# First tokens projected in halves, first stacks copied per projection for four heads, two value projections moved ahead of unit 0, constant products ahead of all

## The chip, the cores and the metric

The kernel runs on 1 core of one Trainium2 chip. The metric is the device time of one execution in microseconds, from three runs of each kernel, of which the median counts.

## The reference

One transformer layer over x of shape 2 x 1024 x 512, 16 heads of 32 features each. Differential attention: two softmaxes with their own query and key projections, the second subtracted with a weight per head, then one value product. After it a normalisation, a gated feed-forward network with weights quantised to three values, and a second normalisation.

```python
q1, k1, q2, k2, v = (heads(x @ w.T) for w in (q1_w, k1_w, q2_w, k2_w, v_w))
attn1 = softmax(q1 @ k1.T / sqrt(32)); attn2 = softmax(q2 @ k2.T / sqrt(32))
out = ((attn1 - lam * attn2) @ v) @ o_w.T
x = layernorm(x + out)
x = layernorm(x + (silu(x @ ternary(w1).T) * (x @ ternary(w3).T)) @ ternary(w2).T)
```

## The kernel before

Attention is cut into 256 units. A unit is one head, 128 queries and 1024 keys, for both softmaxes (a = 0 and a = 1). Sixteen units make a step: four heads (a group, G) times four query tiles. A step works from stacks in SBUF: k_st and q_st hold, for each of the four heads and each a, three slots of 32 partitions with the high and low parts of keys and queries (hi, hi, lo against hi, lo, hi), so that one product over 96 partitions gives float32 scores. The parts come from a projection job, which writes its output to DRAM (qk_parts), and from there the DMA queue copies them into the stacks.

In unit u, TensorE makes the scores of both a (L425), transposes the blended weights of unit u - 3 (L438) and does half of a side job behind each; VectorE takes the row maximum (L788), ScalarE the exponential (L621), VectorE the coefficient, GpSimd blends both maps (L1055, L1058), and ScalarE takes the transposed weights out of PSUM (L629). A side slot s lies behind unit s: its first half is issued in unit s behind a = 1, its second in unit s + 1 behind a = 0. Every fourth slot from 7 on is the value product of four units (L469). The others hold, in this order, the projection jobs (L412) of batch 0, from slot 45 on those of batch 1 (`FIRST_X1_SLOT`), and from 106 on the output projection and the feed-forward tiles. `projection_plan` writes the order of the jobs and their slots; `projection_times` derives from it when each weight is loaded and split.

A projection job (b, g, m, tb) is matrix m (0 q1, 1 k1, 2 q2, 3 k2, 4 v) of group g for 512 tokens tb of batch b. For m < 4 it is 12 products of 128 x 512: x_hi by w_hi, x_hi by w_lo, x_lo by w_hi over four chunks of 128 features. x and w are split by ScalarE (hi: `split_x_hi`, `split_w_hi`) and VectorE or GpSimd (lo: `split_x_lo`, `split_w_lo`). A value job is 32 float32 products of 128 x 128. ScalarE then takes the high part out of PSUM (`take_hi`, L654), VectorE the low one (`take_lo`, L825), into one of two output buffers, and the SP queue stores both parts (`store_job`, L1136). `take_hi` of job p waits until the stores of job p - 2 have landed.

Before unit 0 there is a head: `HEAD_JOBS` = 6 projection jobs, k1 for both token halves, q1 for the first, k2 for both, q2 for the first. SP holds one queue of instructions in program order and issues every DMA of the kernel from it: weights and x, stores of jobs 0 to 2, the stacks of a = 0 for heads 0 and 1, stores of jobs 3 to 5, and then the other six pairs of stack copies. `load_first_stack(a, h)` issues six DMAs, three of 64 KB (q) and three of 128 KB (k) (L1155). TensorE's queue is: the six jobs, scores (0, a = 0), scores (0, a = 1), half of job 6, and so on. ScalarE splits weight 5 in unit 1, ahead of the exponentials of unit 2, and waits there for its load. In later steps `load_stack` loads one head for both a with six DMAs of 128 and 256 KB (L1167), three units ahead of its first use.

## Time and profile before

| what | value |
|---|---|
| time, median of 3 runs | 1320.73 us (1320.25 to 1321.1) |
| time of the profiled execution | 1322.97 us |
| its span | 1321.2 us |
| TensorE clock, mean of the span | 0.972 |
| DMA rate, mean of the span | 144 GB/s |

The profile shows one execution. Its span runs from the first instruction to the last; what lies around it is 1.8 us. Engines are PE (TensorE products), PEld (its weight loads), DVE (VectorE), ACT (ScalarE), POOL (GpSimd) and SP. Busy times of different engines overlap and don't add up to the span. Positions such as 44.05 us are counted from the start of the span.

### The profile page before, as it was taken

The page shows a single profiled execution, that of the slowest core. Times are in us where ns is not written, and L with a number is a line of the kernel's source. Part 1 is how long each engine was busy: PE and PEld are TensorE (multiplying, and loading weights), DVE is VectorE, ACT ScalarE, POOL GpSimd, SP SyncE. Part 2 cuts the span into 40 slices and gives each one's busy share as a digit, 9 for nine tenths or more (in the row PEclk, how much of TensorE's full clock was granted, in tenths as well). Part 3 has the DMA queues.
Part 4 walks back from the last instruction along what each step waited for, and adds up shares of the span by engine and source line. Part 5 has one row for each costly group of instructions (what it writes and reads, how often), then busy time and mean ns, then how long its engine had stood idle before and what let it go on. Part 6 is the DMA issues. An engine that isn't in the chain of part 4 may idle for free.

```text
span 1321.2 us, 30429 instructions
## 1 busy us (share of the span) xinstructions
PE 1203.1 (91%) x11410; PEld 946.4 (72%) x11410; DVE 999.6 (76%) x1855; ACT 1014.8 (77%) x2007; POOL 976.9 (74%) x649
## 2 busy tenths in 40 slices
PE   6599899989989989888999999999999999999798
PEld 4488787878767767756777777777777777777543
DVE  2388787877878868767788888888888888888433
ACT  3387777776778878878888989889889889899231
POOL 2387777766878878888788888888888888888122
PEclk9799999989989999988999999999999999999899
DMA  5759869494595875937161717171626253430300
GB/s 187 216 172 245 252 173 249 148 271 134 180 262 159 227 230 174 269 126 178 34 161 49 184 33 177 48 160 60 145 61 145 73 141 93 102 84 30 100 1 33
DMA packets 133347, 190.51 MB, mean 144 GB/s; under 512 B 14544, under 2 KB 74960, under 8 KB 132816
## 3 DMA queue, kind: packets, MB, share of 16 engines
q1 hardware_dynamic: 133200, 188.55, 52.3%
q8 instruction: 92, 1.51, 0.5%
q14 instruction: 55, 0.45, 0.1%
HBM read 133.83 MB, written 54.66 MB: 143 GB/s over the span
## 4 chain that ended last, share of the span: by engine, by line
PE 23%; DVE 10%; issue 8%; ACT 7%; DMA 3%; SPq 2%; POOL 0%; ACTq 0%; POOLq 0%; DVEq 0%
DVE nmax L788 5%; PE psum L469 5%; PE psum L425 4%; PE psum L519 4%; PE psum L573 3%; PE psum L438 3%; ACT mixT L629 3%; DMA k_st<-qk_parts 3%; ACT e L621 2%; PE psum L494 2%; SPq L1167 2%; PE psum L583 1%; DVE f_half_gate L869 1%; DVE psum L872 1%; ACT f_th L676 1%
## 5 line engine op out<-in xcount | busy, mean ns | idle before, releaser
L788 DVE TENSOR_REDUCE nmax<-psum 128x1 f32<-128x1024 f32 x512 | 623.7, 1218 | 140.5 <-PE psum L425 138.3
L621 ACT ACTIVATE e<-psum,nmax 128x1024 f32<-128x1024 f32 x512 | 573.9, 1121 | 196.6 <-DVE nmax L788 192.4
L1058 POOL TENSOR_TENSOR e<-e 128x1024 f32<-128x1024 f32 x254 | 604.1, 2378 | 21.2
L1055 POOL TENSOR_SCALAR e<-e,coef 128x1024 f32<-128x1024 f32 x254 | 285.3, 1123 | 220.9 <-DVE coef L799 220.0
L425 PE MATMUL psum<-k_st,q_st 96*128 96x512 f32 x1024 | 368.4, 441 | 63.5 <-DMA k_st<-qk_parts 31.6
L438 PE MATMUL psum<-ident,e 128*128 128x128 f32 x2048 | 314.8, 276 | 0.6 <-ACT mixT L629 0.6
L438 PEld LDWEIGHTS psum<-ident,e 128*128 128x128 f32 x2048 | 250.2, 142 | 84.5 <-issue 23.5
L629 ACT ACTIVATE mixT<-psum 128x512 f32<-128x512 f32 x512 | 307.0, 600 | 4.8 <-PE psum L438 4.8
L425 PEld LDWEIGHTS psum<-k_st,q_st 96*128 96x128 f32 x1024 | 168.2, 192 | 118.4 <-ACT e L621 39.2
L469 PE MATMUL psum<-mixT,v_st 128*32 128x128 f32 x4096 | 125.3, 274 | 3.6 <-DMA v_st<-v_rows 1.2
L469 PEld LDWEIGHTS psum<-mixT,v_st 128*32 128x32 f32 x4096 | 108.1, 110 | 16.4 <-issue 8.3
L506 PE MATMUL psum<-f_y_hi,f_w 128*128 128x128 f16 x1056 | 103.0, 220 | 16.2 <-DVE o_lo L837 11.1
L621 ACT ACTIVATION_READ_ACCUMULATOR e<-psum,nmax 128x1 f32 x512 | 104.3, 204 | 0.0
L506 PE MATMUL psum<-f_y_lo,f_w 128*128 128x128 f16 x1056 | 102.5, 220 | 0.0
L412 PE MATMUL psum<-p_x_hi,p_w_hi 128*128 128x512 f32 x256 | 77.7, 424 | 16.9 <-ACT p_x_hi L636 9.3
L506 PEld LDWEIGHTS psum<-f_y_hi,f_w 128*128 128x128 f16 x1056 | 71.8, 98 | 28.5 <-DVE o_lo L837 13.7
L412 PE MATMUL psum<-p_x_hi,p_w_lo 128*128 128x512 f32 x256 | 87.6, 428 | 0.0
L412 PE MATMUL psum<-p_x_lo,p_w_hi 128*128 128x512 f32 x256 | 72.6, 407 | 0.0
L412 PE MATMUL psum<-p_w_raw,p_x_raw 128*128 128x128 f32 x512 | 67.4, 288 | 3.8 <-DVE o_lo L837 3.8
L506 PEld LDWEIGHTS psum<-f_y_lo,f_w 128*128 128x128 f16 x1056 | 70.5, 98 | 0.0
L412 PEld LDWEIGHTS psum<-p_w_raw,p_x_raw 128*128 128x128 f32 x512 | 64.6, 204 | 4.8 <-DVE o_lo L837 4.2
L825 DVE SCALAR_TENSOR_TENSOR p_out_lo<-psum,p_out_hi 128x512 fp32r<-128x512 f32 x64 | 44.0, 688 | 30.6 <-ACT p_out_hi L654 30.5
(105 smaller groups left out, 1251.9 us busy)
## 6 DMA issues: line engine op xcount, KB each, us to landing
k_st<-qk_parts SPq DMA_DIRECT2D x180, 256.0 KB, 6.5
q_st<-qk_parts SPq DMA_DIRECT2D x180, 128.0 KB, 4.9
q_raw<-in_wff SPq DMA_DIRECT2D x48, 352.0 KB, 3.9
qk_parts<-p_out_lo SPq DMA_DIRECT2D x64, 256.0 KB, 3.2
qk_parts<-p_out_hi SPq DMA_DIRECT2D x64, 256.0 KB, 3.6
p_w_raw<-in_w SPq DMA_DIRECT2D x40, 256.0 KB, 4.1
v_st<-v_rows SPq DMA_DIRECT2D x16, 512.0 KB, 4.0
w_ternary<-q_tern SPq DMA_DIRECT2D x24, 176.0 KB, 4.4
```

The source lines that it names most:

```text
L412: last = nc.tensor.matmul(dst, stationary, moving, start=start, stop=stop)
L425: last = nc.tensor.matmul(score_bank[a][:, kb, :], q_st[:, h, a, q * P:(q + 1) * P], k_st[:, h, a, kb * 512:(kb + 1) * 512], start=True, s ...
L438: last = nc.tensor.transpose(flip_bank[t][:, c * P:(c + 1) * P], e[:, n % E_RING, 0, (4 * t + c) * P:(4 * t + c + 1) * P], ident[:])
L469: last = nc.tensor.matmul(pv_bank[h * DH:(h + 1) * DH, :], v_st[:, c, h * DH:(h + 1) * DH], mixT[:, (G * qn + h) % T_RING, c, :], start=c ...
L506: last = nc.tensor.matmul(side_bank(s)[:, m * 256 + f * P:m * 256 + (f + 1) * P], ffn.w13[:, m, c, (2 * g + f) * P:(2 * g + f + 1) * P], y ...
L519: last = nc.tensor.matmul(side_bank(s), gp[:, f, :], ffn.w2[:, f, :], start=f == 0 and gp is ffn.g_hi, stop=f == FC - 1 and gp is ffn.g_lo)
L621: nc.scalar.activation(e[:, n % E_RING, a, :], score_bank[a].rearrange("p b k -> p (b k)"), ACT.Exp, bias=nmax[:, a, n % 2:n % 2 + 1], acc ...
L629: nc.scalar.activation(mixT[:, n % T_RING, 4 * t:4 * t + 4, :], flip_bank[t].rearrange("p (c q) -> p c q", q=P), ACT.Copy).then_inc(evacua ...
L788: nc.vector.tensor_reduce(nmax[:, a, n % 2:n % 2 + 1], score_bank[a], axis=AX.XY, op=ALU.max, negate=True).then_inc(maxed[a], 1)
L825: nc.vector.scalar_tensor_tensor(proj.out_lo[:, p % 2, :], bank, SCORE_SCALE if m % 2 == 0 else 1.0, proj.out_hi[:, p % 2, :].bitcast(F32) ...
L1055: nc.gpsimd.tensor_scalar(e[:, n % E_RING, 1, :], e[:, n % E_RING, 1, :], coef[:, n % SUMS:n % SUMS + 1], 1.0, ALU.mult, ALU.mult).then_in ...
L1058: nc.gpsimd.tensor_tensor(e[:, n % E_RING, 0, :], e[:, n % E_RING, 0, :], e[:, n % E_RING, 1, :], ALU.add).then_inc(blended_pool, 1)
```

## The change

The first x is loaded in halves: 512 tokens of each chunk first (four DMAs of 256 KB), the other 512 tokens behind weights 1 and 2 (two DMAs of 512 KB). Both halves are split separately. The head jobs come in the order k1, q1, k2 for the first tokens, k1, k2 for the second, q2 for the first, and then both value jobs (HEAD_JOBS is 8), so that batch 0 takes up slots 0 to 40 (before 0 to 42), and batch 1 slots 44 to 96 (before 45 to 97). The stacks of step 0 are copied per projection job: behind the store of job p + 1, three DMAs of 256 KB copy job p for all four heads, each into 32 partitions. A score waits for three jobs' copies of its a. ScalarE splits weights 1, 2 and the second half of x around the first jobs, and weight 5 in unit 0. Before the first job TensorE makes 12 products of the matrix `ones` by itself, into a PSUM bank that nobody reads. The rest is renumbering of waits.

```diff
@@ -44,8 +44,10 @@
 PERIOD = 12
-HEAD_JOBS = 6
-FIRST_X1_SLOT = 45
+HEAD_JOBS = 8
+FIRST_X1_SLOT = 43
+X_PARTS = (KC, KC + 2, 2 * KC + 2)
+WARM = 12
 TILE0 = 112
@@ -63,11 +65,14 @@
     for b in range(B):
+        head = [(0, 0, m, tb) for m, tb in ((1, 0), (0, 0), (3, 0), (1, 1), (3, 1), (2, 0), (4, 0), (4, 1), (0, 1), (2, 1))]
         order = [(m, tb) for m, tb in ((1, 0), (1, 1), (0, 0), (3, 0), (3, 1), (2, 0), (4, 0), (4, 1), (0, 1), (2, 1))]
-        if b:
+        if b == 0:
+            jobs += head
+        else:
             jobs += [(b, g, 4, tb) for g in range(NG) for tb in range(2)]
             order = [(m, tb) for m in (1, 0, 3, 2) for tb in range(2)]
-        jobs += [(b, g, m, tb) for g in range(NG) for m, tb in order]
+        jobs += [(b, g, m, tb) for g in range(1 - b, NG) for m, tb in order]
     slots, s = [None] * HEAD_JOBS, 0
@@ -296,11 +301,12 @@
     o_lo_ok = sem("a_o_lo_ok")
-    stack0_in = [sem(f"a_stack0_in{h}") for h in range(G)]
+    stack0_in = [sem(f"a_stack0_in{a}") for a in range(2)]
     lam_in = sem("a_lam_in")
...
     x_in = [sem(f"p_x_in{c}") for c in range(KC)]
+    x_late_in = [sem(f"p_x_late_in{k}") for k in range(2)]
     x_hi_ok = sem("p_x_hi_ok")
@@ -396,18 +402,20 @@
                 if p:
-                    pe.wait_ge(x_hi_ok, KC * (b + 1))
+                    pe.wait_ge(x_hi_ok, X_PARTS[2 if b else tb])
             else:
...
                     pe.wait_ge(s, 16 * (b + 1))
+                for s in x_late_in:
+                    pe.wait_ge(s, 16)
         for k in range(part_ * n, part_ * n + n):
...
             if m < MATS and k == 2 * KC:
-                pe.wait_ge(x_lo_ok, KC * (b + 1))
+                pe.wait_ge(x_lo_ok, X_PARTS[2 if b else tb])
             dst, stationary, moving, start, stop = products[k]
@@ -415,10 +423,10 @@
         i, q, h = n // STEP, n // G % QT, n % G
-        if i == 0 and q == 0 and a == 0:
-            pe.wait_ge(stack0_in[h], 96)
-        elif q == 0 and a == (i == 0):
-            pe.wait_ge(stack_in[h], 96 * (i + 1))
+        if n == 0:
+            pe.wait_ge(stack0_in[a], 144)
+        elif i and q == 0 and a == 0:
+            pe.wait_ge(stack_in[h], 96 * i)
         if n:
@@ -587,6 +595,8 @@
         pe.wait_ge(const_ok, 3)
+        for k in range(WARM):
+            nc.tensor.matmul(psum[:, 0, 0:P], ones[:], ones[:], start=True, stop=True)
         for p in range(HEAD_JOBS):
@@ -629,10 +639,15 @@
-    def split_x_hi(act, b, c):
-        act.wait_ge(x_in[c], 16 * (b + 1))
-        if b:
-            act.wait_ge(product, JOBS_OF_B0)
+    def split_first_x_hi(act, tb, c):
+
+        act.wait_ge(x_late_in[c // 2] if tb else x_in[c], 16)
+        piece = (slice(None), slice(c, c + 1 + tb), slice(tb * 512, (tb + 1) * 512))
+        nc.scalar.activation(proj.x_hi[piece], proj.x_raw[piece], ACT.Copy).then_inc(x_hi_ok, 1)
+
+    def split_x_hi(act, c):
+        act.wait_ge(x_in[c], 32)
+        act.wait_ge(product, JOBS_OF_B0)
         nc.scalar.activation(proj.x_hi[:, c, :], proj.x_raw[:, c, :], ACT.Copy).then_inc(x_hi_ok, 1)
@@ -740,14 +755,16 @@
         for c in range(KC):
-            split_x_hi(act, 0, c)
+            split_first_x_hi(act, 0, c)
         split_w_hi(act, 1)
+        split_w_hi(act, 2)
+        split_first_x_hi(act, 1, 0)
         for p in range(HEAD_JOBS):
+            if p == 3:
+                split_w_hi(act, 3)
             take_hi(act, p, psum[:, 4 + p % 4, :])
             if p == 0:
-                split_w_hi(act, 2)
-            if p == 1:
-                split_w_hi(act, 3)
+                split_first_x_hi(act, 1, 2)
         for u in range(END):
@@ -811,8 +828,13 @@
-    def split_x_lo(dve, b, c):
-        dve.wait_ge(x_hi_ok, KC * b + c + 1)
+    def split_first_x_lo(dve, tb, c):
+        piece = (slice(None), slice(c, c + 1 + tb), slice(tb * 512, (tb + 1) * 512))
+        dve.wait_ge(x_hi_ok, KC + c // 2 + 1 if tb else c + 1)
+        nc.vector.tensor_tensor(proj.x_lo[piece], proj.x_raw[piece], proj.x_hi[piece].bitcast(F32), ALU.subtract).then_inc(x_lo_ok, 1)
+
+    def split_x_lo(dve, c):
+        dve.wait_ge(x_hi_ok, X_PARTS[1] + c + 1)
         nc.vector.tensor_tensor(proj.x_lo[:, c, :], proj.x_raw[:, c, :], proj.x_hi[:, c, :].bitcast(F32),
@@ -1015,8 +1037,10 @@
         for c in range(KC):
-            split_x_lo(dve, 0, c)
+            split_first_x_lo(dve, 0, c)
         for p in range(HEAD_JOBS):
+            if p in (1, 2):
+                split_first_x_lo(dve, 1, 2 * (p - 1))
             take_lo(dve, p, psum[:, 4 + p % 4, :])
@@ -1121,12 +1145,20 @@
-    def load_x(sp, b):
-        if b:
-            sp.wait_ge(product, W_LAST[W_LIST.index((0, NG - 1, MATS))] + 1)
-            sp.wait_ge(x_lo_ok, KC)
+    def load_first_x(sp, tb):
+        if tb == 0:
+            for c in range(KC):
+                sp.dma_start(proj.x_raw[:, c, 0:512], xT[0, c * P:(c + 1) * P, 0:512]).then_inc(x_in[c], 16)
+        else:
+            for k in range(2):
+                sp.dma_start(proj.x_raw[:, 2 * k:2 * k + 2, 512:S],
+                             xT[0, 2 * k * P:(2 * k + 2) * P, 512:S].rearrange("(c p) t -> p c t", p=P)).then_inc(x_late_in[k], 16)
+
+    def load_x(sp):
+        sp.wait_ge(product, W_LAST[W_LIST.index((0, NG - 1, MATS))] + 1)
+        sp.wait_ge(x_lo_ok, X_PARTS[1])
         for c in range(KC):
-            sp.dma_start(proj.x_raw[:, c, :], xT[b, c * P:(c + 1) * P, :]).then_inc(x_in[c], 16)
+            sp.dma_start(proj.x_raw[:, c, :], xT[1, c * P:(c + 1) * P, :]).then_inc(x_in[c], 16)
@@ -1145,15 +1177,16 @@
-    def load_first_stack(sp, a, h):
-
-        for r in range(2):
-            sp.wait_ge(stored[r], 32 * len(range(r, 3 * a + 3, 2)))
-        done = stack_in[h] if a else stack0_in[h]
-        for stack, kind, parts, tokens in ((q_st, 0, (0, 0, 1), slice(0, QB)), (k_st, 1, (0, 1, 0), slice(0, S))):
-            for slot, lo in enumerate(parts):
-                sp.dma_start(stack[slot * DH:(slot + 1) * DH, h, a, :].bitcast(F32),
-                             qk[0, 2 * a + kind, lo, h * DH:(h + 1) * DH, tokens]).then_inc(done, 16)
+    def load_first_stack(sp, p):
+
+        _, _, m, tb = JOBS[p]
+        a, kind = m // 2, m % 2
+        stack, parts = ((q_st, (0, 0, 1)), (k_st, (0, 1, 0)))[kind]
+        tokens = slice(tb * 512, (tb + 1) * 512)
+        sp.wait_ge(stored[p % 2], 32 * (p // 2 + 1))
+        for slot, lo in enumerate(parts):
+            sp.dma_start(stack[slot * DH:(slot + 1) * DH, :, a, tokens].bitcast(F32),
+                         qk[0, m, lo, 0:P, tokens].rearrange("(h d) t -> d h t", h=G)).then_inc(stack0_in[a], 16)
@@ -1242,23 +1275,17 @@
         load_w(sp, 0)
-        load_x(sp, 0)
+        load_first_x(sp, 0)
         load_w(sp, 1)
         load_w(sp, 2)
+        load_first_x(sp, 1)
         sp.dma_start(lam_raw[:], lam.partition_broadcast(P)).then_inc(lam_in, 16)
...
         load_w(sp, 4)
-        for p in range(3):
+        for p in range(HEAD_JOBS):
             store_job(sp, p)
-        load_first_stack(sp, 0, 0)
-        load_first_stack(sp, 0, 1)
-        for p in range(3, HEAD_JOBS):
-            store_job(sp, p)
-        load_first_stack(sp, 1, 0)
-        load_first_stack(sp, 1, 1)
-        for h in range(2, G):
-            for a in range(2):
-                load_first_stack(sp, a, h)
+            if 1 <= p <= 6:
+                load_first_stack(sp, p - 1)
         for u in range(END):
@@ -1277,7 +1304,7 @@
             if u == X1_LOAD_AT:
-                load_x(sp, 1)
+                load_x(sp)
             for c in range(KC):
```

## Rows read from the trace of the kernel before

**Rows 1.** The page: span, and busy time, share and instructions of each engine.
```profile
span 1321.2 us, 30429 instructions
...
PE 1203.1 (91%) x11410; PEld 946.4 (72%) x11410; DVE 999.6 (76%) x1855; ACT 1014.8 (77%) x2007; POOL 976.9 (74%) x649
```

**Rows 2.** Windows of the opening: stretch and length, busy us (instructions), PEclk, DMA, GB/s.
```profile
0.00:31.20 31.20, 21.11 (x73) 15.80 (x73) 8.36 (x9) 10.69 (x14) 6.78 (x14) 1.00 0.54 184
31.20:44.05 12.85, 0.73 (x3) 0.29 (x3) 1.82 (x2) 1.80 (x3) 0.00 (x0) 0.64 0.66 213
44.05:61.60 17.55, 13.15 (x80) 12.03 (x81) 6.91 (x10) 5.73 (x11) 8.11 (x5) 0.88 0.74 216
```

**Rows 3.** Timeline, first two jobs: start, length, engine, line, operation [idle before].
```profile
5.25 1.06 ACT L636 ACTIVATE p_x_hi<-p_x_raw 128x1024 fp32r<-128x1024 f32 x1 [1.07 <-DMA p_x_raw<-in_xT]
...
6.45 0.77 PE L412 MATMUL psum<-p_x_hi,p_w_hi 128*128 128x512 f32 x1 [6.45 <-ACT p_x_hi L636]
...
11.61 0.79 PE L412 MATMUL psum<-p_x_hi,p_w_hi 128*128 128x512 f32 x1 [0.52 <-ACT p_x_hi L636]
...
13.91 1.91 PE L412 MATMUL psum<-p_x_lo,p_w_hi 128*128 128x512 f32 x4
...
15.86 0.60 ACT L654 ACTIVATE p_out_hi<-psum 128x512 fp32r<-128x512 f32 x1 [3.78 <-PE psum L412]
...
17.20 0.33 SPq L1136 DMA_DIRECT2D qk_parts<-p_out_lo  x1
...
18.41 1.07 PE L412 MATMUL psum<-p_x_lo,p_w_hi 128*128 128x512 f32 x4
```

**Rows 4.** Timeline from the first score to unit 4.
```profile
31.19 0.73 PE L425 MATMUL psum<-k_st,q_st 96*128 96x512 f32 x2 [0.83 <-DMA k_st<-qk_parts]
...
31.78 0.42 SPq L1136 DMA_DIRECT2D qk_parts<-p_out_lo  x1
...
35.15 0.60 ACT L654 ACTIVATE p_out_hi<-psum 128x512 fp32r<-128x512 f32 x1 [6.87 <-DMA qk_parts<-p_out_hi]
...
39.25 1.25 SPq L1155 DMA_DIRECT2D q_st<-qk_parts  x3
...
44.05 1.22 PE L425 MATMUL psum<-k_st,q_st 96*128 96x512 f32 x2 [12.12 <-DMA k_st<-qk_parts]
...
45.06 3.55 PE L412 MATMUL psum<-p_w_raw,p_x_raw 128*128 128x128 f32 x16
...
59.76 0.63 ACT L643 ACTIVATE p_w_hi<-p_w_raw 128x512 fp32r<-128x512 f32 x1 [5.93 <-DMA p_w_raw<-in_w]
...
67.87 0.63 PE L425 MATMUL psum<-k_st,q_st 96*128 96x512 f32 x2
...
69.80 1.12 ACT L621 ACTIVATE e<-psum,nmax 128x1024 f32<-128x1024 f32 x1 [0.60 <-DVE nmax L788]
```

**Rows 5.** Windows by what the DMA engines carried (columns as in rows 2).
```profile
6.00:8.00 2.00, 0.77 (x1) 0.29 (x1) 1.22 (x1) 0.41 (x2) 0.00 (x0) 1.00 1.00 381
18.00:19.50 1.50, 1.50 (x8) 1.27 (x7) 0.00 (x0) 0.00 (x0) 0.34 (x1) 1.00 0.93 350
...
49.00:57.00 8.00, 8.00 (x61) 7.34 (x59) 5.59 (x9) 2.69 (x5) 5.21 (x4) 1.00 0.73 209
117.00:119.50 2.50, 2.50 (x16) 2.15 (x16) 1.57 (x3) 1.77 (x5) 2.42 (x2) 1.00 1.02 220
123.00:127.00 4.00, 4.00 (x79) 3.49 (x74) 3.67 (x8) 2.58 (x6) 3.63 (x2) 1.00 1.03 215
125.50:126.00 0.50, 0.50 (x6) 0.50 (x5) 0.49 (x1) 0.00 (x0) 0.50 (x1) 1.00 1.02 179
```

**Rows 6.** Windows of L621 alone: stretch and length, ACT busy (instructions), PEclk, DMA, GB/s.
```profile
126.77:152.00 25.23, 9.66 (x16) 0.93 1.00 284
152.03:190.20 38.17, 19.35 (x32) 1.00 0.61 184
557.64:567.87 10.23, 7.28 (x12) 1.00 0.99 401
```

More of the change, by code:

```diff
@@ L766, in scalar_program @@
                 for c in range(2):
-                    split_x_hi(act, 1, 2 * (u - FIRST_X1_SLOT + 1) + c)
+                    split_x_hi(act, 2 * (u - FIRST_X1_SLOT + 1) + c)
             for c in range(KC):
@@ L1005, in between_halves @@
         if FIRST_X1_SLOT < u <= FIRST_X1_SLOT + KC:
-            split_x_lo(dve, 1, u - 1 - FIRST_X1_SLOT)
+            split_x_lo(dve, u - 1 - FIRST_X1_SLOT)
         for c in range(KC):
```

## The prediction

> **What bounds the kernel now.** I read the page first. TensorE is busy for 91% of the span, no other engine above 77% [rows 1], but that is an average over a long main loop and an opening that differs from it, and the change touches mainly the opening. So next the windows of the opening: TensorE does 21.1 us of work in the first 31.2, then 0.7 us in the 12.85 us up to 44.05, then 13.2 in the next 17.55 [rows 2]. The timeline says what is late in each. Product 0 waits for the halves of x one by one: its fourth operand comes at 11.61, and it ends at 13.91 + 1.91 = 15.82 [rows 3]. Later, scores (0, a = 0) start at 31.19 and scores (0, a = 1) at 44.05, after 12.1 us of waiting for k_st. Behind that is SP: it issues two heads of stacks first, the store of job 3 only at 31.78, so the take of job 5 waits until 35.15, and the stacks of a = 1 are issued at 39.25. Then ScalarE waits 5.9 us for weight 5, whose load stands behind all 48 stack copies, until 59.76. The exponential of unit 4 starts at 69.80 [rows 4]. From there on a unit with a projection in its slot takes 38.17 / 8 = 4.77 us, and one with an empty slot 10.23 / 3 = 3.41 us [rows 6]. I use 69.80 as the mark: what the change gains before it is the head, what it gains behind it is the slots.
>
> **Halves of x.** At 5.25 a weight and one 512 KB chunk had landed, 0.79 MB. The fourth half is there at 1.31 MB, and 0.52 MB more at 381 GB/s [rows 5] is 1.4 us: 6.65. Its split, 512 wide, takes 0.60 as the 512 wide take does [rows 3]: 7.25. From the fourth operand to the end of product 0 were 15.82 - 11.61 = 4.2 us, so product 0 ends at 11.45, 4.4 us earlier. The splits of the second half (1.06 us each, twice on ScalarE, as much on VectorE) lie beside products 0 to 2 and are wanted only by job 3; nothing is charged.
>
> **Constant products.** 12 products of 128 x 128 in float32 cost 3.55 / 16 = 0.22 us each at the lower clock [rows 4], 2.7 us in all, in the time up to 6.45 in which TensorE stands idle [rows 3]; they are done before the first half of x is split at about 5, so they cost nothing. Their use would be the clock. A group of four products takes 1.91 us in product 0 and 1.07 in product 1 [rows 3], which is 1.2 GHz against 2.4. If the clock rose at once, products 0 and 1 would together gain about 2.5 us; if the pause before the real products undoes it, 0. There is a pause and the first four come singly, so I take 0.8. Product 1 took about 3.7 us after product 0, partly at the lower clock: it ends at 11.45 + 3.7 - 0.8 = 14.3.
>
> **The chain of DMAs.** From here I see the DMA engines as the bound. The store of job 1 is issued 1.38 us after its product (17.20 - 15.82, rows 3), at 15.7, both parts by 16.5; stack copy 0 follows and its data starts 0.8 later, as the store of 17.20 did in the window from 18.0 [rows 3, 5]: 17.3. Each further job puts a store of 524 KB and a stack copy of 786 KB (three of 256 KB) on the same queue, against 2.7 us of TensorE. A store runs at 350 to 381 GB/s: 1.4 us. For the stack copy the nearest row is a stretch with little else than stack loads in the later steps: 220 and 215 GB/s with the DMA engines busy all the time [rows 5], against 381 for x into 128 partitions. That is 3.6 us for each copy. Order on SP: store p + 1, copy p. Up to the last copy needed: six copies 21.6, stores 2 to 5 with 5.6, one value store 0.7: 27.9 us, data done at 45.2. A store of 256 KB landed 2.3 us after its issue, about 0.6 after its data, so scores (0, a = 1) can start at about 45.8. That is 1.7 us later than the 44.05 of now. All eight products are done by about 33, so TensorE waits here as it does now, and the clock falls as it does now (0.64 over the wait, rows 2).
>
> The Trainium skill bears on this price: "SBUF — State Buffer", section "Door 1: The DMA port swizzle", says that a transfer into 32 partitions reaches only half of SBUF's DMA ports, 218 GB/s at most. The trace agrees for the big stack loads (215 to 220), and it speaks against the hope from the head's small ones, at 209 GB/s with engines only 0.73 busy [rows 5]; by the page's figure a copy is 3.6 us, the same sum.
>
> **From there to unit 4.** Scores (0, a = 1) at the lower clock take 1.2 us and the first half of job 8 2.8 (six times 1.91 / 4, rows 3); then units 1 and 2 without transposes, 2 x 0.63 for the scores and 2.8 for two halves of jobs, 4.1 us each, and unit 3 with transposes, about 4.7: scores (4, a = 0) 16.9 us later. From 67.87 to 69.80 are 1.9 us more [rows 4]. So the mark falls at 45.8 + 18.8 = 64.6, 5.2 us earlier. What is gone of the 25.75 us that lie there now (44.05 to 69.80) is the wait for weight 5: its load is issued behind the last store, at about 40, and lands near 47.5, while ScalarE wants it near 49.5. The cover is 2 us; if the load is later than that, each us costs one, with the exponentials of unit 1 queued behind the split and TensorE behind them. GpSimd splits it behind the first blend, near 57, and job 10 wants it then; a us may be lost there.
>
> **Slots.** Two projection slots fewer in the loop: 2 x (4.77 - 3.41) = 2.7 us [rows 6]. Against it stands the first reload of the stacks: four units took 25.23 us there instead of 19.1, DMA busy all the time [rows 6]. Slots 12 and 13 held value jobs (256 KB stored) and now hold key and query jobs (512 KB): 0.52 MB more, 1.5 us. Net 1.2, between -2 (the stall also moves at later reloads) and 2.7.
>
> **Sum.** 5.2 + 1.2 = 6.4 us. The profiled execution (1322.97, span 1321.2) becomes 1316.6 with a span of 1314.8; it lies 2.2 us above the median of the runs, 1320.73, so the time shown is 1314.3; I give 1314.
>
> **Rivals.**
> A. The copies run faster than the rows of the reload. For it: 209 GB/s at 0.73 busy is 286 GB/s when full [rows 5], 2.75 us for a copy, six times 0.85 us less: 1309. Against it: those were small copies with pauses that SP's issue set, and this queue is never empty. Chance 0.22.
> B. They run slower, or the reload takes the rest. The worst half microsecond has 179 GB/s [rows 5]: 4.4 us a copy, 4.7 us lost, 1319. That is no measurable change. Chance 0.13.
> C. Slower than before: the new copies are made of 2 KB pieces, where most of the reload's key copies have 4 KB pieces. If a piece into a crowded partition costs a fixed time, a copy costs more than its bytes. The gain is gone when a copy takes 3.6 + 6.4 / 6 = 4.7 us (167 GB/s); at 150 GB/s it is 5.2, and the time 1324. For it: nothing has been seen of 256 KB copies in 2 KB pieces. Against it: the reload's query copies have such pieces, and their stretches show no less than 179. Chance 0.11.
> D. The changed opening does nothing, since TensorE's 91% is what counts: the time would be 1320. Against it: the 12.85 us with 0.7 of work [rows 2]. Chance 0.04, counted with B.
> The forecast has 0.50.
>
> **The numbers.** Likeliest 1314; range 1305 to 1320: A with a net slot gain of 2.7 and the clock's 1.7 on top reaches 1305, B stands at 1319. A measurement here tells 0.2%, 2.6 us, from no change, so faster means under 1318.1. The forecast case gives most of its 0.50 to faster, A all, B a third: faster 0.75, within 0.2% 0.15, slower 0.10.
>
> **What would show it.** Product 0 ends near 11.5 (9.5 if the constant products bring the clock up). Stack copies leave the DMA engines full from about 17 to 45 with 215 to 260 GB/s; scores (0, a = 1) start near 46 behind k_st or q_st. No wait of ScalarE for weight 5 longer than 1 us. The exponential of unit 4 near 64.6, and units 20 to 28 as before. Wrong it would be if TensorE were the last one before scores (0, a = 1), if that score came before 41 (A) or behind 50 (C), or if the distance between unit 4 and the end moved by more than 4 us.

## The result

| kernel | median of the runs | ratio to the kernel before (95%) | span of the profiled execution | exponential of unit 4 | units 4 to 255 |
|---|---|---|---|---|---|
| before | 1320.8 us (4 runs) | | 1321.2 us | 69.80 us | 1149.8 us |
| changed | 1308.65 us (4 runs, 1305.67 to 1309.47) | 0.9906 (0.9881 to 0.993) | 1307.5 us | 65.13 us | 1140.0 us |

The change makes the kernel 12 us faster. 1314 was forecast, with a range of 1305 to 1320. The last two columns split the 13.7 us between the two spans: 4.7 before the mark at unit 4, where 5.2 were forecast, and 9.8 in the units from there to the last, where 1.2 were (they add up to 14.5; 0.8 is given back behind unit 255). Most of this section is about the second number.

The first rows of the profile page, for [rows 1]: 12 constant products more, otherwise the same work.

```profile
span 1307.5 us, 30455 instructions
...
PE 1200.7 (92%) x11434; PEld 943.2 (72%) x11434; DVE 1005.9 (77%) x1857; ACT 1015.3 (78%) x2009; POOL 977.1 (75%) x649
```

The opening of the changed kernel in windows, as [rows 2], the first cut again at 31.20, the others at its own scores (0, a = 1) and its own mark. TensorE is busy for 29.1 us of the first 31.2 instead of 21.1 (5.5 us of it are the constant products, 7.3 the two value jobs), is then idle for 13.8 of 15.6 us, and after that is busy without a gap, where the kernel before lost 4.4 of 17.55. The DMA engines are full over the whole wait.

```profile
0.00:31.20 31.20, 29.10 (x157) 25.64 (x158) 9.23 (x12) 11.70 (x17) 6.26 (x14) 1.00 0.85 253
31.20:46.78 15.58, 1.75 (x7) 0.84 (x6) 1.98 (x3) 1.97 (x4) 0.00 (x0) 0.61 1.05 274
46.78:65.13 18.35, 18.34 (x75) 14.59 (x76) 12.36 (x19) 12.33 (x23) 11.77 (x8) 0.87 0.33 116
```

The timeline of the changed kernel, for [rows 3, 4]. The constant products run from 1.66 to 7.15. The fourth operand of product 0 comes at 8.64 (before 11.61), the product ends at 9.91 + 1.07 = 10.98. The first stack copy is issued at 15.93. The takes then wait for stores that stand behind copies (5.02 us at 25.38). Scores (0, a = 1) start at 46.78, and the wait for weight 5 is gone: it is split at 50.40 as soon as ScalarE is free.

```profile
1.66 5.49 PE L599 MATMUL psum<-ones 128*128 128x128 f32 x24 [1.66 <-POOL eps L1111]
...
8.64 0.50 PE L420 MATMUL psum<-p_x_hi,p_w_hi 128*128 128x512 f32 x1
...
9.91 1.07 PE L420 MATMUL psum<-p_x_lo,p_w_hi 128*128 128x512 f32 x4
...
12.94 0.33 SPq L1168 DMA_DIRECT2D qk_parts<-p_out_lo  x1
...
15.93 1.44 SPq L1188 DMA_DIRECT2D k_st<-qk_parts  x3
...
25.38 0.60 ACT L669 ACTIVATE p_out_hi<-psum 128x512 fp32r<-128x512 f32 x1 [5.02 <-DMA qk_parts<-p_out_hi]
...
37.92 1.22 PE L433 MATMUL psum<-k_st,q_st 96*128 96x512 f32 x2 [6.19 <-DMA k_st<-qk_parts]
...
46.78 1.22 PE L433 MATMUL psum<-k_st,q_st 96*128 96x512 f32 x2 [7.64 <-DMA q_st<-qk_parts]
...
50.40 0.62 ACT L658 ACTIVATE p_w_hi<-p_w_raw 128x512 fp32r<-128x512 f32 x1
...
65.13 1.12 ACT L631 ACTIVATE e<-psum,nmax 128x1024 f32<-128x1024 f32 x1 [0.61 <-DVE nmax L805]
```

What the DMA engines carried, windows as [rows 5]. They are full in each; 356 to 379 GB/s while a store goes through, 203 to 219 while a stack copy does, 263 over the 30 us of the chain.

```profile
16.00:17.00 1.00, 1.00 (x6) 0.81 (x5) 0.19 (x1) 0.54 (x1) 0.00 (x0) 1.00 1.02 379
25.00:26.00 1.00, 1.00 (x12) 1.00 (x11) 0.00 (x0) 0.60 (x1) 0.00 (x0) 1.00 1.05 219
27.00:28.00 1.00, 1.00 (x12) 1.00 (x11) 0.00 (x0) 0.00 (x0) 0.00 (x0) 1.00 1.01 356
...
43.00:44.00 1.00, 0.00 (x0) 0.00 (x0) 0.00 (x0) 0.00 (x0) 0.00 (x0) 0.50 0.98 203
17.00:47.00 30.00, 16.17 (x101) 13.97 (x100) 4.75 (x7) 4.34 (x9) 1.54 (x2) 0.79 1.01 263
```

**Where the loop gained.** The gain between the starts of the exponentials of units, changed against before: units 4 to 20 lose 3.4 us, 20 to 44 gain 1.5, 44 to 52 gain 6.4, 52 to 64 gain 2.4, 64 to 96 gain 1.2, 96 to 120 gain 1.9, the rest loses 0.3. So two thirds lie in eight units, 44 to 51, the first ones that hold value jobs of batch 1. The windows of these eight units, first of the kernel before, with its fall of the clock, then of the changed kernel; the columns are those of [rows 2], and the third from the right is the granted clock.

```profile
268.40:316.90 48.50, 42.29 (x388) 37.70 (x387) 33.57 (x57) 32.69 (x61) 27.91 (x16) 0.89 0.79 213
...
270.00:274.00 4.00, 2.09 (x12) 1.17 (x11) 2.22 (x3) 3.39 (x7) 3.13 (x2) 0.96 1.06 367
274.00:280.00 6.00, 4.95 (x21) 4.65 (x22) 1.93 (x5) 5.83 (x10) 3.48 (x2) 0.50 1.04 244
```

```profile
265.70:307.70 42.00, 40.79 (x414) 36.78 (x413) 34.18 (x57) 29.68 (x60) 27.91 (x16) 1.00 0.84 216
```

In the kernel before TensorE is busy for 2.1 of 4 us from 270 on, and then runs at the lower level (0.50, 1.2 GHz) for 6 us. The timeline of the kernel before names the wait: ScalarE splits two chunks of x of batch 1 (2.00 us) and only then takes the value output of slot 43 out of its bank; VectorE waits 2.49 us for that, and TensorE 1.70 us for the bank, which its first value job in slot 45 needs. That job's half takes 3.78 us, where such a half takes 1.95 at 2.4 GHz. The same happens once more in unit 49: the value output of slot 47 is copied by VectorE at 300.12, behind a part of the split of x (2.16 us) and other work, and TensorE waits 2.05 us for the bank.

```profile
272.51 2.00 ACT L636 ACTIVATE p_x_hi<-p_x_raw 128x1024 fp32r<-128x1024 f32 x2
...
274.70 0.29 DVE L837 TENSOR_TENSOR o_lo<-psum,o_hi 128x128 fp32r<-128x128 f32 x1 [2.49 <-ACT o_hi L694]
...
275.05 3.78 PE L412 MATMUL psum<-p_w_raw,p_x_raw 128*128 128x128 f32 x16 [1.70 <-DVE o_lo L837]
...
297.17 2.16 DVE L816 TENSOR_TENSOR p_x_lo<-p_x_raw,p_x_hi 128x1024 fp32r<-128x1024 f32 x1
...
300.12 0.28 DVE L837 TENSOR_TENSOR o_lo<-psum,o_hi 128x128 fp32r<-128x128 f32 x1
```

Slot 44 lies on the other bank, last used by a job long done, so in the changed kernel TensorE has half a job at hand while it would wait; of the two waits one of 1.20 us is left. Over the whole loop the clock records of the trace put the kernel before at the lower level for 44.4 us in ten places, the changed one for 30.7 in seven.

### The profile page after: what moved, and what is told of

Read it like the earlier page. It is cut to its first block, busy times and chain, and to the rows that moved or that the text cites. A ratio compares the mean times of both kernels' runs of the same rounds, so it can differ in the third digit from the quotient of the medians.

```text
span 1307.5 us, 30455 instructions
## 1 busy us (share of the span) xinstructions
PE 1200.7 (92%) x11434; PEld 943.2 (72%) x11434; DVE 1005.9 (77%) x1857; ACT 1015.3 (78%) x2009; POOL 977.1 (75%) x649
## 4 chain that ended last, share of the span: by engine, by line
PE 44%; DVE 17%; issue 12%; DMA 10%; ACT 9%; SPq 6%; POOL 1%; ACTq 0%; DVEq 0%; POOLq 0%
PE psum L433 9%; DVE nmax L805 9%; PE psum L420 9%; PE psum L477 8%; DMA k_st<-qk_parts 7%; PE psum L446 6%; SPq L1200 4%; PE psum L527 4%; ACT mixT L639 3%; PE psum L581 3%; ACT e L631 3%; PE psum L502 2%; DMA qk_parts<-p_out_hi 2%; PE psum L591 1%; DVE f_half_gate L891 1%
## 5 line engine op out<-in xcount | busy, mean ns | idle before, releaser
L1082 POOL TENSOR_TENSOR e<-e 128x1024 f32<-128x1024 f32 x254 | 604.0, 2378 | 21.1
L433 PE MATMUL psum<-k_st,q_st 96*128 96x512 f32 x1024 | 369.0, 442 | 61.5 <-DMA k_st<-qk_parts 27.3
L514 PEld LDWEIGHTS psum<-f_y_hi,f_w 128*128 128x128 f16 x1056 | 71.9, 98 | 28.6 <-DVE o_lo L859 13.7
L420 PE MATMUL psum<-p_w_raw,p_x_raw 128*128 128x128 f32 x512 | 62.3, 276 | 1.2 <-DVE o_lo L859 1.2
L420 PEld LDWEIGHTS psum<-p_w_raw,p_x_raw 128*128 128x128 f32 x512 | 59.5, 192 | 1.9 <-DVE o_lo L859 1.7
```

The lines of the kernel that those rows point to most:

```text
L420: last = nc.tensor.matmul(dst, stationary, moving, start=start, stop=stop)
L433: last = nc.tensor.matmul(score_bank[a][:, kb, :], q_st[:, h, a, q * P:(q + 1) * P], k_st[:, h, a, kb * 512:(kb + 1) * 512], start=True, s ...
L514: last = nc.tensor.matmul(side_bank(s)[:, m * 256 + f * P:m * 256 + (f + 1) * P], ffn.w13[:, m, c, (2 * g + f) * P:(2 * g + f + 1) * P], y ...
L1082: nc.gpsimd.tensor_tensor(e[:, n % E_RING, 0, :], e[:, n % E_RING, 0, :], e[:, n % E_RING, 1, :], ALU.add).then_inc(blended_pool, 1)
```

## The experiments

Every ratio is to the kernel before, timed beside it on the same chip; the intervals are 95%.

| kernel | ratio | interval | mark at unit 4 | units 44 to 51 | units 4 to 255 | of these at the lower clock |
|---|---|---|---|---|---|---|
| before | | | 69.8 | 48.5 | 1149.8 | 44.4 |
| changed | 0.9906 | 0.9881 to 0.993 | 65.1 | 42.1 | 1140.0 | 30.7 |
| changed, again | 0.9901 | 0.9879 to 0.9922 | 65.8 | 42.2 | 1135.9 | 30.7 |
| values back, slot 45 | 0.9984 | 0.9962 to 1.0007 | 66.0 | 48.5 | 1148.1 | 51.2 |
| slot 45 | 0.9959 | 0.9936 to 0.9982 | 65.4 | 48.1 | 1146.6 | 51.2 |
| slot 45, x load at 42 | 0.9959 | 0.9939 to 0.9978 | 65.1 | 44.5 | 1142.9 | 34.1 |
| slot 45, x split at 42 | 0.9937 | 0.9922 to 0.9953 | 65.5 | 44.8 | 1142.3 | 44.4 |
| values ahead only | 0.9993 | 0.9973 to 1.0012 | 74.4 | 42.0 | 1142.6 | 37.5 |
| no constant products | 0.9938 | 0.9917 to 0.9958 | 66.5 | 41.0 | 1138.1 | 27.3 |
| third slot from ScalarE | 0.9893 | 0.9869 to 0.9918 | 64.6 | 42.7 | 1141.0 | 41.0 |
| queries in two parts | 0.9889 | 0.9871 to 0.9908 | 61.3 | 41.0 | 1137.9 | 30.7 |
| filled empty slots | 0.9882 | 0.9862 to 0.9901 | 64.5 | 41.0 | 1134.2 | 20.5 |
| filled reloads | 0.9945 | 0.9926 to 0.9963 | 64.9 | 49.2 | 1146.0 | 27.3 |
| queries in two parts, filled slots | 0.9875 | 0.9853 to 0.9896 | 62.1 | 41.0 | 1136.3 | 17.1 |

The four columns on the right are of one profiled execution each. Single executions differ: the kernel before gave 1312 to 1326 us on one of the chips, while its first four lay within 1 us. So the ratios carry the verdicts, and the columns say where a difference lies. The four kernels "values back", "slot 45", "slot 45, x load at 42" and "values ahead only" ran on one chip, "changed, again", "x split at 42" and the two filled ones on a second, "no constant products", "third slot" and "queries in two parts" on a third, the last row on a fourth; a difference between two ratios from different chips rests on the kernel before having been timed beside both.

### The changed kernel again

No edit.

> The changed kernel once more, beside the others on one chip. If its first comparison holds (ratio 0.9906): ratio 0.988 to 0.993, about 1308 to 1310 us, with 25 to 38 us of the loop (units 4 to 255) at the lower clock against 44 before.

0.9901 (0.9879 to 0.9922), 30.7 us of the loop at the lower clock. The gain of about 1% stands in a second comparison.

### The head alone, the values alone

The changed kernel with its head only:

```diff
-HEAD_JOBS = 8
-FIRST_X1_SLOT = 43
+HEAD_JOBS = 6
+FIRST_X1_SLOT = 45
...
+        load_first_stack(sp, HEAD_JOBS - 1)
```

> The changed kernel with the value jobs of group 0 back in slots 0 and 1 (HEAD_JOBS 6) and batch 1 back at slot 45, so that slots, x load and weight loads of the loop stand as in the kernel before; only the head differs. Theory H (the head is worth what the mark shows, 4.7 us at the exponential of unit 4, and the other 8 to 10 us come from the loop's slots): about 1316 us. Rival R (the loop's gain hangs on the head, for example on where the DMA queue stands when the loop begins): about 1309 us.

The kernel before with the values ahead only:

```diff
-HEAD_JOBS = 6
-FIRST_X1_SLOT = 45
+HEAD_JOBS = 8
+FIRST_X1_SLOT = 43
...
-        for p in range(3, HEAD_JOBS):
+        for p in range(3, 6):
             store_job(sp, p)
         load_first_stack(sp, 1, 0)
         load_first_stack(sp, 1, 1)
+        for p in range(6, HEAD_JOBS):
+            store_job(sp, p)
```

> The kernel before with the two value jobs of group 0 moved into its head (HEAD_JOBS 8, batch 1 from slot 44, x at unit 39), its stores behind the first two pairs of stacks; x whole, stacks per head, no constant products. Theory H: the loop's 8 to 10 us come with it and the head's 4.7 do not: 1311 to 1313 us, the exponential of unit 4 between 66 and 70 us. Rival R: about 1318 us.

Neither is faster beyond its interval: 0.9984 and 0.9993. The profiles say why. With the head alone the mark comes at 66.0, 3.8 us earlier (theory H had 4.7), but units 44 to 51 take 48.5 us, the number of the kernel before. With the values ahead alone they take 42.0, the number of the changed kernel, and the loop is 7.2 us shorter, where H had 8 to 10; but the mark comes 4.6 us later, at 74.4. The timeline of that kernel shows the cause, the cover of which the prediction spoke: ScalarE now splits weight 5 in unit 0, the load still stands behind all stack copies of SP, and the wait is 13.15 us, with the exponential of unit 1 behind it.

```profile
43.87 1.22 PE L425 MATMUL psum<-k_st,q_st 96*128 96x512 f32 x2 [7.23 <-DMA k_st<-qk_parts]
...
60.74 0.63 ACT L643 ACTIVATE p_w_hi<-p_w_raw 128x512 fp32r<-128x512 f32 x1 [13.15 <-DMA p_w_raw<-in_w]
61.28 1.10 ACT L621 ACTIVATE e<-psum,nmax 128x1024 f32<-128x1024 f32 x1
```

So rival R, by which the loop's gain hangs on the head, is out. The two parts need each other: one brings the slots, the other takes the copies from in front of weight 5. My numbers for both kernels (1316, and 1311 to 1313) were too low by 3.6 and more than 7 us; for the second I had left out this wait.

### Batch 1 from slot 45

One constant of the changed kernel:

```diff
-FIRST_X1_SLOT = 43
+FIRST_X1_SLOT = 45
```

> The changed kernel with batch 1 starting at slot 45 as before instead of 44, its x still loaded at unit 39. Theory L (the loop gained because the 2 MB of x of batch 1 are loaded three units earlier, away from the stack reload of unit 45): 1309 to 1311 us. Rival S (it gained because batch 1 starts and ends a slot earlier): 1313 to 1315 us.

The same with the load of x three units later:

```diff
-FIRST_X1_SLOT = 43
+FIRST_X1_SLOT = 45
...
-X1_LOAD_AT = JOB_SLOT[W_LAST[W_LIST.index((0, NG - 1, MATS))]] + 2
+X1_LOAD_AT = JOB_SLOT[W_LAST[W_LIST.index((0, NG - 1, MATS))]] + 5
```

> As the one with batch 1 at slot 45, and x of batch 1 loaded at unit 42 as in the kernel before. Theory L: 4 to 6 us slower than the same with the load at 39, so about 1315 us, with the loss between units 44 and 52. Rival S: no slower than that one.

Slot 45 gives 0.9959 (0.9936 to 0.9982), 0.0058 above the repeated changed kernel (0.9901), and the two intervals do not touch: some 7.6 us hang on batch 1 starting one slot later (with both intervals, between about 3.5 and 12). Theory L falls: with the load at 42 the ratio is the same 0.9959, not 4 to 6 us more. The windows of units 44 to 51 of the two kernels, one line each:

```profile
262.90:311.00 48.10, 42.39 (x389) 37.72 (x388) 33.74 (x56) 32.66 (x61) 27.89 (x16) 0.89 0.69 177
```

```profile
264.50:309.00 44.50, 38.28 (x389) 33.91 (x388) 33.99 (x57) 32.55 (x61) 27.88 (x16) 1.00 0.74 191
```

The same number of products is 42.39 us busy in one and 38.28 in the other, the clock 0.89 and 1.00. TensorE waits for the value bank in both, 3.3 us in all in the first and 3.8 in the second, and the fall came behind the shorter waits. What decides it I have not found. Over all profiles it goes with the slot: of the five profiles with batch 1 from slot 45 (the kernel before among them) four have a fall that begins in unit 44, of the nine from slot 44 none; one of these nine, with filled reloads, has one that begins in unit 45. The clock recorded for every execution says the same of the whole kernel: its mean is 0.971 for the kernel before (31 executions) and for slot 45 (10), and 0.9755 for the repeated changed kernel (6). By an estimate from these, 0.0045 of 1310 us, that is 5.9 us of TensorE at full clock, against the 7.6 of the ratios.

One part of the 7.6 us has nothing to do with the clock. Units 52 to 63 take 2.4 to 2.5 us less than in the kernel before in all nine profiles with slot 44, and 0.0 less in all four other runs with slot 45; no profile has a fall of the clock there. Each job of batch 1 stands one side slot earlier, so other jobs lie beside the value products of these units, and TensorE's waits over 0.2 us in them add up to 1.2 us in the changed kernel and 2.8 in the one before. Why this placing is the shorter one no run shows.

### The split of x ahead of the value product

Batch 1 from slot 45, but x split as early as in the changed kernel:

```diff
-            if u in (FIRST_X1_SLOT - 1, FIRST_X1_SLOT):
+            if u in (42, 43):
                 for c in range(2):
-                    split_x_hi(act, 2 * (u - FIRST_X1_SLOT + 1) + c)
+                    split_x_hi(act, 2 * (u - 42) + c)
...
-        if FIRST_X1_SLOT < u <= FIRST_X1_SLOT + KC:
-            split_x_lo(dve, u - 1 - FIRST_X1_SLOT)
+        if 43 < u <= 43 + KC:
+            split_x_lo(dve, u - 44)
```

> The changed kernel with batch 1 from slot 45, but x of batch 1 still split by ScalarE in units 42 and 43 (in the other slot-45 kernels the splits stood in 44 and 45). Theory C (the value product of slot 43 leaves its bank late because ScalarE splits x in unit 45; TensorE waits for that bank with nothing to do, the clock falls, and units 44 to 52 pay): no fall of the clock at unit 44, units 44 to 52 in 41 to 44 us instead of 48.1, 1309 to 1311 us. Rival S (a first slot of 45 costs in itself): units 44 to 52 in 47 us or more, 1314 to 1316 us.

Between the two theories: 44.8 us for the eight units (C: 41 to 44, S: 47 or more), 0.9937 (0.9922 to 0.9953). The profiled execution still has a fall there, its mean is 0.92. The second and third line are its units 44 to 47 and 48 to 51:

```profile
264.70:309.50 44.80, 40.71 (x389) 36.39 (x388) 34.16 (x56) 28.92 (x58) 27.91 (x16) 0.92 0.74 187
...
264.67:289.04 24.37, 20.29 (x180) 17.62 (x179) 19.23 (x30) 14.32 (x29) 13.71 (x8) 0.86 0.78 189
289.04:309.47 20.43, 20.42 (x212) 18.75 (x211) 14.93 (x27) 14.59 (x30) 14.19 (x9) 1.00 0.70 185
```

| kernel | units 44 to 47 | units 48 to 51 |
|---|---|---|
| before | 24.1 | 24.4 |
| slot 45 | 23.6 | 24.5 |
| slot 45, x load at 42 | 21.5 | 23.0 |
| slot 45, x split at 42 | 24.4 | 20.4 |
| changed | 21.5 | 20.6 |

The early split works in the second four units: the wait of 2.05 us in unit 49 is gone, and they take 20.4 us, as in the changed kernel, where the two other slot-45 kernels need 23.0 and 24.5. So 2.6 to 4.1 us of the profiles hang on the split. In the first four the fall stays: with no side job in unit 44, TensorE waits 1.11 and 2.40 us for ScalarE's exponentials there. Only the kernel without a fall (x load at 42) takes 21.5 us as the changed one does. By the ratios the early split gains 2.9 us on slot 45, which is within the intervals, and 4.8 us are left to the repeated changed kernel; 2.4 of these are the ones of units 52 to 63. That the fall at unit 44 makes up the rest is likely from the profiles, not shown by a run of its own.

### Constant products in empty slots and ahead of reloads

```diff
         if s not in SLOT:
+            if 41 <= s <= 105:
+                if part_ == 0:
+                    wait_for_bank(pe, s)
+                for k in range(4):
+                    nc.tensor.matmul(side_bank(s)[:, 0:P], ones[:], ones[:], start=True, stop=True)
             return
```

> The changed kernel with four constant products (128 x 128, of the matrix ones) in each half of every empty side slot from 41 to 105; they compute nothing that is used. Theory C: about 1 us of work more in each of 10 to 12 units, all beside ScalarE's work, holds the clock up around units 98 to 112: 1 to 4 us faster than the changed kernel. Rival W (TensorE's work counts): up to 8 us slower.

```diff
+        if 1 <= i <= 6 and q == 0 and a == 0 and h:
+            for k in range(8):
+                nc.tensor.matmul(score_bank[0][:, 0, 0:P], ones[:], ones[:], start=True, stop=True)
+        if i and q == 0 and a == 0:
+            pe.wait_ge(stack_in[h], 96 * i)
```

> The changed kernel with eight constant products ahead of the wait for the next step's stack, heads 1 to 3 of steps 1 to 6, 18 places of 1 us each. Theory C: TensorE's idle stretches at units 17, 33 and 66 shorten, fewer falls of the clock there, the stall of the DMA itself stays: between 0 and 4 us faster. Rival W: where no stall covers them they cost 1 us each, 5 to 12 us slower.

The first went the way of the clock theory: with work added, the loop is not longer but 1.7 us shorter in the profile (1134.2 against 1135.9 us, with 20.5 against 30.7 us at the lower clock), and the mean clock of the executions is 0.980 (5) against 0.9755 (6) on the same chip. The same 14 us around the empty slots 41 and 42, first in the repeated changed kernel, then with the slots filled: the clock goes from 0.76 to 1.00. (A fall that begins in unit 42 is in five of the seven profiles with slot 44 and these slots empty, and in neither of the two with them filled.)

```profile
252.00:266.00 14.00, 12.19 (x113) 9.73 (x113) 11.43 (x17) 12.70 (x23) 8.60 (x5) 0.76 0.42 124
```

```profile
252.00:266.00 14.00, 12.04 (x137) 9.96 (x136) 12.59 (x20) 12.70 (x23) 9.62 (x6) 1.00 0.54 139
```

The ratio, 0.9882 against 0.9901, points the same way, but the intervals overlap, so a gain is not shown; of rival W, a loss of more than about 1 us is out. The second went the way of W: 0.9945. The falls at units 17 and 66 are gone from its trace (the profiles of the changed kernel have none at 33), and units 16 to 19 take 25.3 us, where the repeated changed kernel has 25.5, so next to nothing was won there. Eight products cost 1.95 us, twice what I had reckoned, and at the reload of step 3, where little else was waited for, the eight units take 49.2 us instead of 42.2.

### The parts of the head

No run takes back the halves of x, the order of the jobs or the copies per job by themselves, so what each of them gives of the head's 4.7 us is not shown. These runs test the constant products and what bounds the copies.

```diff
-WARM = 12
+WARM = 0
```

> The changed kernel without the 12 constant products. Theory O (they bring the clock up before product 0, but the DMA queue bounds the head behind it): product 0 takes the lower clock and ends 1.3 to 2 us later than at 10.98, scores (0, a = 1) 1 to 2 us later than at 46.8, 0 to 2 us slower in all. Rival: they do nothing, product 0 ends at the same place.

The timeline without the constant products: the second group of product 0 wholly and the third in part at the lower clock (1.91 for four products, where it is 1.09 with them), its end at 12.53 and scores (0, a = 1) at 48.20. The level is read from these lengths; the granted clock on record is 1.00 over the first 15 us in both kernels.

```profile
9.49 1.91 PE L420 MATMUL psum<-p_x_hi,p_w_lo 128*128 128x512 f32 x4
11.20 1.33 PE L420 MATMUL psum<-p_x_lo,p_w_hi 128*128 128x512 f32 x4
...
12.57 0.60 ACT L669 ACTIVATE p_out_hi<-psum 128x512 fp32r<-128x512 f32 x1 [0.63 <-PE psum L420]
...
48.20 1.22 PE L433 MATMUL psum<-k_st,q_st 96*128 96x512 f32 x2 [7.53 <-DMA q_st<-qk_parts]
```

With them product 0 ends 1.55 us earlier, and the head is 0.7 to 1.4 us shorter at the mark (66.5 against 65.8 and 65.1), as theory O had it. The ratio, 0.9938 (0.9917 to 0.9958), is 4.9 us above the repeated changed kernel's, more than the mark shows, and the two intervals overlap. Its profiled execution, with a span of 1305.3 us, shows no such loss. Whether the rest is real is open.

Third copy from ScalarE's queue:

```diff
-        for slot, lo in enumerate(parts):
+        for slot, lo in enumerate(parts[:2]):
...
             take_hi(act, p, psum[:, 4 + p % 4, :])
+            if p >= 2:
+                load_third_slot(act, p - 2)
```

> The changed kernel with the third copy of each first stack (partitions 64 to 95) issued from ScalarE's queue behind the take of job p + 2 instead of from SP. Theory P (copies are slow because partitions 0 to 63 share DMA ports, and a second queue lets 64 to 95 be written beside them): scores (0, a = 1) 3 to 7 us earlier than at 46.8, the DMA rate from 20 to 45 us over 300 GB/s. Rival E (the 16 DMA engines are taken up whichever queue they serve): within 1 us of the changed kernel.

Scores (0, a = 1) came at 46.05 instead of 46.78 and 47.48 in the two runs of the changed kernel, and the DMA rate from 20 to 45 us was 286 GB/s instead of 267 (repeated run). That is close to rival E, within 1.5 us; P's 3 to 7 us are out. A second queue did not lift the rate of this mix of stores and copies by much.

Query stacks in two parts:

```diff
-        tokens = slice(tb * 512, (tb + 1) * 512)
+        tokens = slice(tb * 512, (tb + 1) * 512) if kind else slice(0, 256)
...
                 load_first_stack(sp, p - 1)
+        for a in range(2):
+            load_late_q(sp, a)
...
             pe.wait_ge(stack0_in[a], 144)
+        elif n == 2 * G:
+            pe.wait_ge(stack0_late[a], 48)
```

> The changed kernel with only the first 256 tokens of the query stacks copied ahead (three DMAs of 128 KB for each a) and the other 256 behind all other first copies, waited for by unit 8. Theory D (the DMA queue bounds the head, a copy costs its bytes at about 220 GB/s): 2 x 0.39 MB fewer ahead of scores (0, a = 1), 3.6 us earlier, the mark at unit 4 two to four us earlier and the time too. Rival: something else is late by then (the value stores, the weights), less than 1 us.

Both scores of unit 0 in this kernel:

```profile
36.95 1.22 PE L436 MATMUL psum<-k_st,q_st 96*128 96x512 f32 x2 [4.85 <-DMA k_st<-qk_parts]
43.52 1.22 PE L436 MATMUL psum<-k_st,q_st 96*128 96x512 f32 x2 [5.35 <-DMA q_st<-qk_parts]
```

43.52 is 3.3 and 4.0 us earlier than in the two runs of the changed kernel, for 0.79 MB fewer ahead of it: at 215 to 220 GB/s that is 3.6 us. The mark is 3.9 to 4.6 us earlier. So the bytes of the copies set the head here. The ratio, 0.9889, is lower than the changed kernel's by 0.0012 to 0.0017 only, within the intervals.

The two that pointed down, together:

> The query stacks in two parts together with the constant products in the empty side slots from 41 to 105. If the two gains add (head 3 to 4 us, clock 0 to 3 us on the changed kernel's ratio of 0.990): ratio 0.985 to 0.988, 1301 to 1305 us, mark at unit 4 near 61, at most 25 us of the loop at the lower clock. If the loop's falls of the clock give the head's gain back: 0.989 to 0.991.

Its edits are the diffs of the queries in two parts and of the filled empty slots. 0.9875 (0.9853 to 0.9896), 1302.2 us: the fastest kernel of this study, 1.25% faster than the one before. Against the changed kernel the intervals still overlap. It lies inside what was expected if the gains add, and 17.1 us of the loop are at the lower clock.

## Why the prediction was right, and where it was off

**Halves of x.** The mechanism is right, but two errors cancel in the number. Product 0 ended at 10.98, where I had 11.45 before any use of the constant products. The fourth operand came only at 8.64, not at 7.25: I had moved the first half of x at 381 GB/s, and between 4 and 7 us the queue moved 213, with the DMA engines 0.72 busy.

```profile
4.00:7.00 3.00, 3.00 (x16) 3.00 (x15) 0.78 (x1) 1.31 (x3) 1.27 (x1) 1.00 0.72 213
```

The 1.4 us lost there came back through the clock: from that operand to the end of the product were 2.3 us instead of 4.2. Without the constant products it ended at 12.53, 1.1 us later than the 11.45 forecast for that case.

**Constant products.** The price was wrong by half. In the trace a float32 product of 128 x 128 is two records, so the 3.55 us that I divided by 16 were eight products. A value job has 16 products, not the 32 of the description ahead of the prediction, and the 12 constant ones took 5.49 us, not 2.7. They end at 7.15, behind the first half of x (split at 4.60), and still cost nothing, because the fourth half is the one waited for. So that forecast held, but not for the reason given. Their use was bigger than the 0.8 us I took for the two products together, 1.55 us at the end of product 0: both ran at the length of 2.4 GHz from the second group of product 0 on.

**The chain of DMAs.** Right. Copy 0 was issued at 15.93 (forecast 16.5), scores (0, a = 1) started at 46.78 (45.8), with the engines full; the chain was some 1.5 us longer than summed. The stack copies ran at 203 to 219 GB/s; rivals A and B are out, and C too: these copies in pieces of 2 KB went at the rate of the reload's, so no fixed cost of a piece shows. The sentence of the Trainium skill that spoke against faster copies ("SBUF — State Buffer", "Door 1: The DMA port swizzle") held here in size, and the query stacks in two parts confirm its price.

**To unit 4.** Right: 18.35 us from that score to the mark (18.8). Weight 5 was covered.

**Slots.** This is the step that failed in size: "Net 1.2, between -2 and 2.7" measured 9.8 in the profile. Its first term, two projection slots fewer at 1.36 us each, can't be found at its place: slots 41 and 42 fall empty, yet units 41 to 43 take 15.7 us against 14.9, and in no profile with these slots empty are they shorter than before. Units 20 to 40 gain 2.3 us instead. Its second, the slower first reload, is of the right size in one profile and less in the other (26.4 and 25.5 us against 25.3, so 1.1 and 0.2, where 1.5 was charged); the jobs in slots 12 and 13 are two query jobs, of the same bytes. Units 4 to 15 lose 2.3 and 1.1 us besides, which the sum did not have. What is missing above all is a third term: the change also moves the first slot of batch 1 from 45 to 44, and that is worth 7.6 us by the ratios (slot 45 against the changed kernel). I read the slots only as a count. The prediction's own sign of being wrong came true here: it allowed 4 us between unit 4 and the end, and that distance shrank by 9.0. The rows that would have told stood in the same trace: a clock of 0.89 over units 44 to 51, against 1.00 at units 20 to 27 [rows 6], and a TensorE wait for the bank of slot 43. Asked what a job in slot 44 does there, they give the sign and a bound: units 44 to 51 took 48.5 us, and eight units at the 4.77 of [rows 6] are 38.2, so 10 us lay there, of which the change took back 6.4. The 2.4 us of units 52 to 63 they don't give.

**The verdict.** Faster was forecast with 0.75. The measured gain is 12 us where 6.4 was the forecast: the head's term was right to half a microsecond, the loop's was too small by 8.6 in the profile. That 1308.65 lies in the range is luck in part: the range reached down to 1305 for faster copies with a net slot gain of 2.7, and that is not what happened.

## What to carry to other kernels

- Do not count slots or instructions that a change moves; look for the place in the trace where the moved work would lie, and at the granted clock there. Here a stretch at 0.89 in the middle of a busy loop marked the place: with 26 more TensorE records in them, the eight units became 6.4 us shorter.
- A wait can cost twice: for its own length, and for the time at 1.2 GHz that may follow. In units 44 to 51 of the kernel before, TensorE waits for 6.2 us, and the clock costs about 4 more (the same products took 42.39 us in one slot-45 profile and 38.28 in the other).
- Moving a whole list of jobs by one slot changes which job meets which other work. Twelve units became 2.4 us shorter by that alone, in every profile.
- When a queue is full, price a change in bytes at the rate of the same kind of copy under load, not at that of a sparse one. And check what is queued behind it: one weight load behind the copies turned a gain of 7 us into none.

## What the runs showed that I had not expected

- TensorE work that computes nothing did not make the kernel slower: with eight constant products in each of nine empty slots, 31 us of the loop at 1.2 GHz became 20 in the profile, and the ratio is 0.9882 beside 0.9901. The same kind of work ahead of the reloads also raised the mean clock (0.981) and made the kernel some 6 us slower.
- Executions of the same kernel on one chip differ by up to 14 us (1312 to 1326 for the kernel before), and between the two profiles of the changed kernel, 5.4 us apart in span, the loop differs by 4.1 us with the same 30.7 us at the lower clock. Verdicts under half a percent need many executions; a profile alone doesn't give them.
- Three copies of 32 partitions each did not run much faster when the third, into partitions 64 to 95, came from a second queue: 286 GB/s against 267 over 25 us.
